# Passes of sums worked by groups of four node tiles in every stage of a graph network kernel

**Profile.** How to read it: one execution, slowest core, us unless ns; L and a number is a source line. 1 busy time by engine, 2 the same in 40 slices (tenths; PEclk the granted TensorE clock), 3 DMA queues, 4 the chain that set the end, 5 groups by cost and what they waited for, 6 DMA issues and landing times. The chain is left out here.

```text
span 4616.9 us, 54434 instructions
## 1 busy us (share of the span) xinstructions
PE 3435.0 (74%) x14436; PEld 1770.1 (38%) x14437; DVE 2852.0 (62%) x7613; ACT 798.1 (17%) x1473; POOL 2269.3 (49%) x2223
## 2 busy tenths in 40 slices
PE   4655689988889789998888756666666666477767
PEld 2222233443334333443333434444444444333333
DVE  8787778877888788787788833333433333481121
ACT  2333100000000100001000123333333333100000
POOL 3000367665777467675777556666666666100000
PEclk6555799988999899898999877778777777587768
DMA  4565533323333233322333223333333333254324
GB/s 111 137 145 137 121 71 73 70 52 84 72 76 72 64 72 78 69 69 71 74 76 71 52 60 69 72 69 70 72 70 69 70 69 70 64 174 148 111 88 146
DMA packets 487431, 392.94 MB, mean 85 GB/s; under 512 B 304148, under 2 KB 401108, under 8 KB 486964
## 3 DMA queue, kind: packets, MB, share of 16 engines
q1 hardware_dynamic: 314804, 252.60, 20.5%
q0 software_dynamic: 69376, 76.41, 9.9%
q10 hardware_dynamic: 102912, 60.10, 5.3%
HBM read 314.22 MB, written 67.53 MB: 83 GB/s over the span
## 5 line engine op out<-in xcount | busy, mean ns | idle before, releaser
L998 POOL DMA_INDIRECT arena<-tab_d,sS x1284 | 1430.1, 1114 | 676.0 <-issue 363.7
L1633 PE MATMUL ps<-arena 128*65 128x512 f32 (+1 forms) x3200 | 1420.9, 590 | 110.2 <-DVE arena L2396 67.9
L2396 DVE SCALAR_TENSOR_TENSOR arena<-arena 128x512 f32<-128x512 f32 (+1 forms) x1600 | 1040.7, 713 | 230.1 <-remote 175.5
L1033 POOL DMA_INDIRECT arena<-h_d,sS x831 | 796.2, 958 | 513.4 <-issue 231.9
L1633 PEld LDWEIGHTS ps<-arena 128*65 128x65 f32 x3200 | 427.6, 142 | 854.8 <-issue 624.0
L1394 PE MATMUL ps<-arena 128*128 128x250 f16 x939 | 239.3, 395 | 182.9 <-PEq L627 182.6
L1783 PE MATMUL ps<-ident,arena 128*128 128x128 f32 x831 | 171.4, 341 | 253.7 <-DMA arena<-in_edge_attr_dram 126.2
L1800 PE MATMUL ps<-arena,W1ca 128*128 128x512 f32 (+1 forms) x440 | 306.4, 788 | 14.8 <-ACT arena L1278 9.9
L1595 PEld LDWEIGHTS ps<-arena 128*65 128x65 f32 x2568 | 200.3, 139 | 279.6 <-issue 155.7
L2123 DVE TENSOR_SCALAR arena<-arena 128x128 f16<-128x128 f16 x939 | 237.0, 252 | 76.9 <-DVEq L627 76.6
L1882 PE MATMUL ps<-arena 128*128 128x512 f16 (+1 forms) x1400 | 273.1, 356 | 2.3 <-DMA arena<-c_d 2.3
(11 more groups left out here) (321 smaller groups left out, 3490.4 us busy)
## 6 DMA issues: line engine op xcount, KB each, us to landing
arena<-c_d SPq DMA_DIRECT2D x100, 781.2 KB, 4.3
arena<-c_d SPq DMA_DIRECT2D x300, 256.0 KB
c_d<-arena ACTq DMA_DIRECT2D x15, 2500.0 KB, 10.2
arena<-in_edge_attr_dram SPq DMA_DIRECT2D x195, 128.0 KB
arena<-low_d SPq DMA_DIRECT2D x195, 126.0 KB
arena<-tab_d,sS POOLq DMA_INDIRECT x1284
arena<-c_d SPq DMA_DIRECT2D x100, 192.0 KB
c_d<-arena ACTq DMA_DIRECT2D x15, 1250.0 KB, 8.7
```

The source lines that it names most:

```text
L998: eng.indirect_dma_start(out=zrow[:, b, k, :], out_offset=None, in_=tab_d, in_offset=bass.IndirectOffsetOnAxis(ap=sS[:, c:c + 1], axis=0))\
L1033: eng.indirect_dma_start(out=zin[:, b, k, D:2 * D], out_offset=None, in_=h_d, in_offset=bass.IndirectOffsetOnAxis(ap=ids, axis=0)).then_in ...
L1633: mm = eng.matmul(acc_ps[hh][0:DA, 0:w], G[:, t, hh, :], prod[:, slot, 0:w], start=(t == 0), stop=(t == T - 1))
L2396: V.scalar_tensor_tensor(prod[:, slot, 0:w], Eb[:, gi % 2, hh, 0:w], qe[:, t, hh:hh + 1], cs, ALU.max, ALU.mult).then_inc(g_pr, 1)
```

**Old kernel.**

| | us |
|---|---|
| median of 3 runs | 4621.43 (4621.05 to 4629.06) |
| profiled execution | 4618.63 |
| its span | 4616.9 |
| PE busy | 3435.0 (74%) |
| DVE busy | 2852.0 (62%) |
| ACT busy | 798.1 (17%) |
| POOL busy | 2269.3 (49%) |

**Reference program.**

```python
def sage(x, src, dst):                      # third layer, N = 3125, 64 features
    inv_deg = 1 / max(in_degree, 1)
    h = x
    for i in range(3):
        agg = segment_sum(h[src], dst) * inv_deg
        h = agg @ Wl[i].T + b[i] + h @ Wr[i].T
        h = relu(gamma[i] * (h - h.mean(0)) * rsqrt(h.var(0) + 1e-5) + beta[i])
        outs.append(h)
    return concatenate(outs) @ Wp.T + bp
def gcn(x, src, dst):                       # fourth layer, edges and self loops
    h = x @ W.T + b
    d = rsqrt(out_degree)                   # degrees count the self loop
    return segment_sum(d[src] * d[dst] * h[src], dst) / in_degree
h = relu(layernorm(x)); x = x + sage(h, src, dst)
h = relu(layernorm(x)); x = x + gcn(h, src, dst)
```

**Change tried.** Every stage from the first pass on is worked in seven groups: six of four node tiles (512 columns, one PSUM bank) and one of a single tile, with a semaphore step for each group. A pass can begin when the parts of its first group are made, except that the PSUM banks must be free. Sums are kept, multiplied, and given to ScalarE bank by bank. The statistics are added up by bank: one shift from the first bank's mean, then sums and sums of squares for each bank, joined at the end. In the first pass VectorE sums the counts tiles in ring slots 0 and 2, ScalarE those in slots 1, 3 and 4, and the turned features are made between the tiles, in an eighth bank. ScalarE also writes the first bfloat16 part after the first two layers. The products with zeros that opened and closed the banks are gone, and the register loops over layers are written out. Constants, weights' copies and cleared buffers are made earlier or by GpSimd. The branch for other inputs (`dense` 0) is changed likewise and left out here, as are the removed lines, which stand above.

```diff
--- before.py
+++ after.py
...
+BY_VECTOR, BY_SCALAR = (0, 2), (1, 3, 4)
+DEGREE_AFTER = (2, 4, 6)
+TURN_AT = (3, 7, 11, 15, 18, 20, 22)
+def summed_upto(t, slots):
+    return sum(1 for u in range(t + 1) if u % RING in slots)
...
+        wst = sb("wst", [128, PASSES, D])
+        iw = sb("iw", [D, L2, 2 * D])
...
+        junk = y.rearrange("p t d -> p (t d)").bitcast(f16)[:, 0:N]
...
+        def columns_in(gi):
+            return slice(gi * BANK, min(gi * BANK + BANK, N))
+        def chunk(c):
+            return slice(tiles_of(c)[0], tiles_of(c)[-1] + 1)
...
+                for k in range(PASSES):
                     for t in range(T):
...
+                        n = k * T + t - RING
+                        if n >= 0:
+                            eng.wait_ge(s_ringf, n + 1)
+                            if n < T and n % RING in BY_VECTOR:
+                                eng.wait_ge(s_rings, summed_upto(n, BY_VECTOR))
+                            if n < T and n % RING in BY_SCALAR:
+                                eng.wait_ge(s_ringa, NGR + summed_upto(n, BY_SCALAR))
                         eng.dma_start(cnt[:, t % RING, 0:N], c16_d[t, :, 0:N]).then_inc(s_ring[t % RING], 16)
...
             barrier(eng, 3)
+            eng.memset(hp3[:, :, 0:D], 0.0)
+            eng.drain().then_inc(s_const, 1)
+            eng.memset(aggT[D:128, :], 0.0)
...
+            def deviations_of(k, c):
+                eng.wait_ge(s_var, k)
+                eng.activation(std[:, chunk(c)], stat[:, chunk(c)], ACT.Sqrt).then_inc(s_std, 1)
+            def keep_turned(gi):
+                w = len(tiles_of(gi)) * P
+                eng.wait_ge(s_trall, gi + 1)
+                eng.activation(hTall[:, gi * BANK:gi * BANK + w], turned_ps[:, 0:w], ACT.Copy).then_inc(s_hTc, 1)
+            def sender_degree(t):
+                eng.wait_ge(s_ring[t % RING], 16 * (t // RING + 1))
+                eng.drain()
+                eng.activation(junk, cnt[:, t % RING, 0:N], ACT.Copy, accum_out=odeg[:, t:t + 1]).then_inc(s_ringa, 1)
+            dense = is_dense(eng)
+            with eng.If(dense == 1):
+                for c in range(NGR):
+                    deviations_of(4 + c, c)
+                    if c in DEGREE_AFTER:
+                        sender_degree(BY_SCALAR[DEGREE_AFTER.index(c)])
+                for t in range(RING):
+                    if t in TURN_AT:
+                        keep_turned(TURN_AT.index(t))
+                for t in range(RING, T):
+                    if t in TURN_AT:
+                        keep_turned(TURN_AT.index(t))
+                    if t % RING in BY_SCALAR:
+                        sender_degree(t)
...
+            for k in range(L2):
+                for gi in range(NGR):
+                    eng.wait_ge(s_y, NGR * k + gi + 1)
+                    eng.activation(yT[:, columns_in(gi)], allT_ps[0:D, columns_in(gi)], ACT.Identity, bias=bnc[:, 0, k:k + 1])\
+                       .then_inc(s_yc, 1)
+                eng.wait_ge(s_bn, k + 1)
+                eng.activation(bnst[:, 2:3], bnst[:, 3:4], ACT.Sqrt).then_inc(s_bns, 1)
+                eng.wait_ge(s_scale, k + 1)
+                for gi in range(NGR):
+                    eng.activation(hTall[:, columns_in(gi)], yT[:, columns_in(gi)], ACT.Relu, bias=bnst[:, 6:7],
+                                   scale=bnst[:, 5:6]).then_inc(s_hTall, 1)
+                if k < L2 - 1:
+                    for c in range(NGR):
+                        eng.wait_ge(s_back, NGR * k + c + 1)
+                        eng.activation(tab[:, chunk(c), :], tiles_ps[:, chunk(c), 0:D], ACT.Copy).then_inc(s_backc, 1)
+                        eng.drain()
+                        eng.activation(hp12[:, chunk(c), 0:D], tab[:, chunk(c), :], ACT.Copy).then_inc(s_backc, 1)
+                if k == 0:
+                    deviations(4 + NGR)
+            for c in range(NGR):
+                deviations_of(5 + NGR + c, c)
+                eng.wait_ge(s_trall, NGR + c + 1)
+                eng.activation(hTall[:, c * BANK:c * BANK + len(tiles_of(c)) * P],
+                               tiles_ps[0:D, chunk(c), :].rearrange("p t n -> p (t n)"), ACT.Copy).then_inc(s_hTc, 1)
...
+            def turn_features(gi):
+                eng.wait_ge(s_h, 2 + gi + 1)
+                if gi:
+                    eng.wait_ge(s_hTc, gi)
+                for j, t in enumerate(tiles_of(gi)):
+                    last = eng.transpose(turned_ps[:, j * P:(j + 1) * P], h[:, t, :], ident[:, :])
+                last.then_inc(s_trall, 1)
+            def sums(k, flag):
+                if 0 < k < L2:
+                    eng.wait_ge(s_xd, NGR * k)
+                    eng.wait_ge(s_backc, 2 * NGR * k)
+                if k == L2:
+                    eng.wait_ge(s_xd, NGR * (L2 + 1))
+                if not flag:
+                    eng.wait_ge(s_parts, NGR * (k + 1))
                 for t in range(T):
...
+                    if flag:
+                        if t % 4 == 0:
+                            eng.wait_ge(s_parts, NGR * k + t // 4 + 1)
+                        eng.wait_ge(s_ring[t % RING], (k * (T // RING) + t // RING + 1) * 16)
+                        for part in (hp12, hp3):
+                            for gi in range(NGR):
+                                mm = eng.matmul(allT_ps[:, columns_in(gi)], part[:, t, :], cnt[:, t % RING, columns_in(gi)],
+                                                start=(t == 0 and part is hp12), stop=(t == T - 1 and part is hp3))
+                                if t == T - 1 and part is hp3:
+                                    mm.then_inc(s_aggp, 1)
...
+                    if t < T - 1:
+                        mm.then_inc(s_ringf, 1)
+                    else:
+                        eng.drain().then_inc(s_ringf, 1)
+                    if k == 0 and t in TURN_AT:
+                        turn_features(TURN_AT.index(t))
+            def later_stages(flag):
+                eng.wait_ge(s_const, 5)
+                for k in range(L2):
+                    sums(k, flag)
+                    if k == 0:
+                        eng.wait_ge(s_hTc, NGR)
+                    for gi in range(NGR):
+                        eng.wait_ge(s_aggT, NGR * k + gi + 1)
+                        eng.matmul(allT_ps[0:D, columns_in(gi)], wst[:, k, :], aggT[:, columns_in(gi)], start=True, stop=False)
+                        eng.matmul(allT_ps[0:D, columns_in(gi)], wT[:, 3 + k, :], hTall[:, columns_in(gi)], start=False, stop=True)\
+                           .then_inc(s_y, 1)
                     for t in range(T):
...
+                        if t % 4 == 0:
+                            eng.wait_ge(s_hTall, NGR * k + t // 4 + 1)
+                        mm = eng.matmul(tiles_ps[:, t, :], hTall[:, t * P:(t + 1) * P], iw[:, k, :], start=True, stop=True)
+                        if t % 4 == 3 or t == T - 1:
+                            mm.then_inc(s_back, 1)
+                for c in range(NGR):
+                    eng.wait_ge(s_h, 2 + NGR + c + 1)
+                    for t in tiles_of(c):
+                        mm = eng.transpose(tiles_ps[0:D, t, :], h[:, t, :], ident[:, :])
+                    mm.then_inc(s_trall, 1)
+                    eng.wait_ge(s_hTc, NGR + c + 1)
+                    for t in tiles_of(c):
+                        mm = eng.matmul(tiles_ps[:, t, 0:D], hTall[:, t * P:(t + 1) * P], wT[:, 9, :], start=True, stop=True)
+                    mm.then_inc(s_y, 1)
+                sums(L2, flag)
+                for gi in range(NGR):
+                    eng.wait_ge(s_aggT, NGR * L2 + gi + 1)
+                    for t in tiles_of(gi):
+                        r = rows_of(t)
+                        mm = eng.matmul(tiles_ps[0:r, t, 0:D], aggT[:, t * P:t * P + r], wst[:, L2, :], start=True, stop=True)
+                    mm.then_inc(s_y, 1)
+            dense = is_dense(eng)
...
+            eng.wait_ge(s_wT, 1)
+            for k in range(L2):
+                for j in range(2):
+                    V.tensor_copy(wst[j * D:(j + 1) * D, k, :], wT[:, k, :])
+                V.tensor_copy(iw[:, k, 0:D], ident[0:D, 0:D])
+                V.tensor_copy(iw[:, k, D:2 * D], wT[:, 6 + k, :])
+            for j in range(2):
+                V.tensor_copy(wst[j * D:(j + 1) * D, L2, :], ident[0:D, 0:D])
+            V.memset(bns[:, :, :], 0.0)
             for gi in range(NGR):
...
+            def normed_rows(k, c):
+                j = chunk(c)
+                V.tensor_reduce(stat[:, j], x[:, j, :], AX.X, ALU.add)
+                V.drain()
+                V.tensor_scalar(stat[:, j], stat[:, j], 1.0 / D, None, ALU.mult)
+                V.drain()
+                V.tensor_tensor(xc[:, j, :], x[:, j, :], stat[:, j].unsqueeze(2).to_broadcast([P, len(tiles_of(c)), D]), ALU.subtract)
+                V.drain()
+                V.tensor_tensor(sq[:, j, :], xc[:, j, :], xc[:, j, :], ALU.mult)
+                V.drain()
```

(212 more changed lines are left out.)

80 lines of the change are left out of this document (25 added, 55 removed).

**Outcome.** Run time went down by 2.9%.

| | before | after |
|---|---|---|
| median, 8 runs each | 4620.01 us | 4484.54 us |
| range | 4596.26 to 4629.06 | 4473.55 to 4490.93 |
| profiled execution | 4618.63 us | 4487.45 us |
| its span | 4616.9 us | 4485.6 us |
| from the end of the second layer to the end | 591.3 us | 459.3 us |

The ratio is 0.9713 (95% interval 0.9692 to 0.9734): 2.9% faster. It is taken over all runs, so it is not quite the quotient of the two medians. The last row of the table is counted from the end of VectorE's last operation of the second layer.

A forecast was written before the change was run, and what follows sets the result against it. The prediction took stages in series over the last 590 us as the bound. Savings of 18 (first pass), 54 (two interludes), 17 and 13 (before the last pass) and 12 (end), about 114 us, gave 4508 us, range 4482 to 4538.

The forecast's parts named there:

- the clock at the products: Products of each layer: clock still fast at their start gives 3 us; keeping 2.4 GHz could give another 20 us, little counted.
- last pass and end: From the start of the last pass to the end of the run: working by groups saves 12 us.
- Statistics: Between a layer's products and their scaling, in each of the first two interludes: statistics by groups save 9 us.
- Back products and parts: End of each of the first two interludes: back products overlapping with the making of parts save 9.5 us.
- Dropped zero products and the keeping of sums: Each of the first two interludes: dropping the zero products saves 2 us, keeping the sums by groups 3.5 us.
- First pass: Pass behind the second layer: 18 us shorter, ten degree tiles on VectorE, fifteen on ScalarE; sixth column tile still waits.
- Normalization in front of the last pass: Normalization and output features before the last pass: 13 us saved, VectorE becoming the limit at roughly 7 us a group.
- The strongest case for slower: Straight-code passes: fetching breaks the stream, four passes at 1.2 GHz lose up to 68 us each, about 4780 us; slower 0.03.

**Why the prediction was right.**

The prediction of 4508 us and its direction held. The measured median of 4484.54 us is at the low edge of the range (4482 to 4538), because one term was much too small.

- **Main cause.** Of the 132 us that the two profiled executions differ by, 116 lie from the first layer's products on, where steps that ran one behind the other over all 25 node tiles now run group by group. From a layer's first product to the next pass, 64.2 and 63.6 us became 34.0 each. The largest single part of this comes from keeping the sums bank by bank, since it takes away both its own 3.6 us of idle time and the slow clock behind it: with only that wait put back into the changed kernel, the stretch from the end of the second layer to the end of the run took 499.1 instead of 459.3 us, 40 us more. The two other waits that were put back alone cost less: 17 us for the variance over whole rows, 23 us for VectorE held until all back products were copied.
- **The step that was mis-sized: the clock at the products.** The prediction took 3 us a layer from the clock still being fast at the start, and named 20 us in all as possible if it held. It held: the three layers' products took 12.5 us each instead of 23, 10.5 us a layer and 31 in all. Evidence for it was in the profile before: behind an idle time of 3.6 us its first pair took 1.32 us in the second layer and 1.04 in the third, and all from the third pair on 1.97. That left open whether the gap or the float32 products themselves bring the clock down, and the prediction leaned to the products. It is the gap: with the kernel before changed only in this wait, its products of layers 2 and 3 took 12.5 us too.
- **The other terms, by stretch.** The terms of the forecast, laid beside the same stretches of the trace:

| stretch | foreseen | measured |
|---|---|---|
| end of second layer to first products | 21.5 | 16.0 |
| products to next pass, layers 1 and 2 | 43 | 59.8 |
| products to next pass, layer 3 | 26.5 | 26.8 |
| passes 2 and 3, up to their products | 11 | 14.2 |
| last pass and end | 12 | 15.2 |
| sum | 114 | 132.0 |

The clock alone accounts for about 22 of these us, more than the 18 that the sum was short by. The other terms erred both ways and nearly cancelled, which is luck.

- **Statistics: right in kind, a little large.** Foreseen were 9 us a layer. From the last product to the first scaling it took 13.1 us before and 5.6 after, 7.5 less. With the variance put back over whole rows, 5.05 us came back in each layer: the rest is about what ScalarE's copy of all products out of PSUM took at once before, 2.9 us, of which only the last bank's is left.
- **Back products and parts: a little small.** Foreseen were 9.5 us; the 27.5 us from the first scaling to the next pass became 15.9, 11.6 less, although the back products kept their 11.0 us. With VectorE held in the changed kernel until all groups were copied, the next pass began 7.7 us later.
- **Dropped zero products and the keeping of sums: small.** Foreseen were 5.5 us a pass together, the passes up to their products became 6.8 to 7.4 us shorter.
- **First pass: too large.** Foreseen were 18 us and 3.5 more for keeping its sums, 16.0 came for both. VectorE kept the sums 3.4 us long before, and that is hidden now, so the pass itself gave about 12.6. One wait behind the grouped preparation was named (for the sixth counts tile); three came, two of 4.9 and 8.1 us for counts tiles and one of 2.0 us for ScalarE. With no degree sums at all it took 9.7 us less from first sum to first product than the changed kernel: the waits for tiles went, and one of 8.5 us for ScalarE's copy of the first turned features came. Sharing the degrees was still needed: with all degree sums given to VectorE in the changed kernel, the run behind the second layer took 39.7 us more, as much as the wait in front of the products cost, 28 of them in the first pass and 10 in the first layer, whose products were then slow behind a gap of 11.9 us. The end of the second layer and the first products then lay 128.6 us apart, more than the 116.5 of the kernel before, so grouping without sharing makes the first pass longer.
- **Normalization in front of the last pass: the pace right, the gain too large.** VectorE is the limit at 7.2 us a group (TensorE's turns begin at 4372.36, 4379.52, 4386.69), against 7 foreseen. But of 13 us foreseen only 9.3 came: from the first scaling of the third layer to the last pass 62.5 us became 53.2. That layer 3 as a whole came out as foreseen is this error and the clock's against each other.
- **The strongest case for slower did not come.** The 350 sums of a written-out pass take 68.3 to 68.4 us, those of the loops took 67.7 to 68.4; fetching the code costs nothing that shows.

What stays open is what wins the fast clock back. Float32 products that began slow stayed slow to their end though TensorE was fully busy. But being float32 is not the reason alone: in the kernel before, the 25 float32 turns of features (128 columns each) in front of the last pass began at granted clock 0.50 behind a gap of 15.80 us and ended at 1.00, and those in front of the first pass sped up too. Nor does a fast start last by itself: the last products of the kernel before, behind a gap of 3.60 us, began at 1.00 and fell while TensorE was busy. The turns, then the last products (columns of the second and third block: the stretch, its us, TensorE busy, its weight loads, VectorE, ScalarE, GpSimd, then the granted clock):

```profile
4486.39 4.84 PE L1864 MATMUL ps<-ident,h 128*64 128x128 f32 x25 [15.80 <-DVEq L2729]
```

```profile
4486.40:4489.40 3.00, 3.00 (x15) 2.49 (x16) 0.00 (x0) 0.00 (x0) 0.00 (x0) 0.50 0.00 0
4490.40:4491.20 0.80, 0.80 (x8) 0.56 (x6) 0.00 (x0) 0.00 (x0) 0.00 (x0) 1.00 0.00 0
```

```profile
4594.90:4596.00 1.10, 1.10 (x10) 1.10 (x11) 0.00 (x0) 0.00 (x0) 0.00 (x0) 1.00 0.00 0
4596.00:4598.00 2.00, 2.00 (x12) 2.00 (x12) 0.00 (x0) 0.00 (x0) 0.00 (x0) 0.55 0.03 8
```

No run put the same gap ahead of products of another type or shape, so the cause is not shown.

**What to carry to other kernels.**

When one engine hands a result over in PSUM, hand it over bank by bank: the gain is not only the wait, but that TensorE goes on at the fast clock into work that, as here, does not raise the clock by itself. Price such a gap with the slow clock for all of that work behind it, here 10.5 us a layer for a gap of 3.6. When a step is cut into pieces on a busy engine, look for what that engine now reaches later (here the degree sums that free buffers) and share that work first.

**What the runs showed of the hardware that was not expected.**

Behind a gap of 2.77 us of TensorE, with the wait for all kept banks put back, float32 products of 512 columns ran at granted clock 0.50 (1.2 GHz) to their end in the second layer, 23.6 us, with TensorE busy 22.00 of 22 us; behind 0.88 us or none they ran at 1.00 (2.4 GHz) to their end, 12.5 us. Gaps between these two were not tried ahead of such products. The fall can come after the products have begun: in the third layer of the kernel before, behind 3.60 us, the first pair took 1.04 us, the second 1.75, all later ones 1.97. In the kernel before, the float16 products that open a pass also began at 0.50, and seven of them took 2.78 us; but the sums behind them reached 1.00, and 350 took 68 us. So TensorE won the fast clock back in the float16 sums and in the float32 turns, and did not in the float32 products.
